# Four PSUM banks and 32-row strips for the spreads of a recurrence, bias and statistics moved off TensorE and VectorE

**Trace summary.** One profiled execution on the slowest core, in us unless ns is written; L12 is line 12 of the kernel. 1 busy time (PEld: TensorE's weight loads), 2 busy tenths in 40 slices (PEclk: granted clock), 3 DMA queues, 4 the chain that ended last, 5 costly groups with the idle time before them and its releaser, 6 DMA issues. The chain is left out here.

```text
span 865.4 us, 9401 instructions
## 1 busy us (share of the span) xinstructions
PE 824.2 (95%) x3154; PEld 422.1 (49%) x3154; DVE 552.7 (64%) x851; ACT 318.5 (37%) x548; POOL 487.3 (56%) x617
## 2 busy tenths in 40 slices
PE   2899999999999999998998999999999999999996
PEld 1334333323333333342446776666665767476644
DVE  2678888878888898898964426534544455342651
ACT  3314403423033321572474255225342425224314
POOL 1485868758672796578844347333652454334722
PEclk9899999999999999996998999999999999999998
DMA  9210000000000000011104000000000200200002
GB/s 357 93 50 2 0 1 0 1 0 1 1 0 1 0 1 1 3 47 51 46 25 154 0 14 12 25 1 14 13 1 0 86 13 2 73 1 13 12 1 97
DMA packets 10929, 26.19 MB, mean 30 GB/s; under 512 B 1154, under 2 KB 2178, under 8 KB 10500
## 3 DMA queue, kind: packets, MB, share of 16 engines
q1 hardware_dynamic: 10884, 25.61, 8.4%
HBM read 21.41 MB, written 4.19 MB: 30 GB/s over the span
## 5 line engine op out<-in xcount | busy, mean ns | idle before, releaser
L1236 POOL TENSOR_TENSOR St<-St,rT 128x512 f32<-128x512 f32 x128 | 151.6, 1201 | 54.7 <-DVE St L1042 45.6
L1042 DVE TENSOR_TENSOR_SCAN St<-dT,bank 128x512 f32<-128x512 f32 x128 | 152.7, 1210 | 3.9 <-PE bank L480 1.8
L467 PE MATMUL bank<-vT,c_sel_row 64*128 64x512 f32 x256 | 118.5, 653 | 7.1 <-DVE St L1042 7.1
L1236 POOL TENSOR_TENSOR xm<-xm,xnT 128x512 f32<-128x512 f32 x80 | 94.0, 1194 | 44.3 <-DVE xm L963 44.3
L738 ACT ACTIVATE AT<-bank,c_shrink 128x512 f32<-128x512 f32 (+3 forms) x128 | 59.6, 531 | 143.8 <-PE bank L584 143.8
L960 DVE TENSOR_TENSOR bank<-bank,kT 128x512 f32<-128x512 f32 x128 | 86.5, 689 | 32.5 <-PE bank L467 31.8
L1236 POOL TENSOR_TENSOR AT<-AT,c_causal 128x128 f32<-128x128 f32 x128 | 66.1, 540 | 66.9 <-ACT AT L738 66.1
L960 DVE TENSOR_TENSOR x<-bank,x 128x512 f32<-128x512 f32 x64 | 43.6, 686 | 62.1 <-PE bank L528 43.5
L467 PEld LDWEIGHTS bank<-vT,c_sel_row 64*128 64x128 f32 x256 | 34.1, 190 | 76.4 <-issue 39.3
L963 DVE SCALAR_TENSOR_TENSOR xm<-bank,vecs,delta 128x512 f32<-128x512 f32 x80 | 57.9, 740 | 18.8 <-PE bank L417 18.8
L738 ACT ACTIVATE xh<-x,sc 128x512 f32<-128x512 f32 x64 | 50.3, 814 | 36.0 <-POOL sc L1236 35.0
(11 more groups left out here) (151 smaller groups left out, 1545.2 us busy)
## 6 DMA issues: line engine op xcount, KB each, us to landing
grow_of<-c_in_grow SPq DMA_DIRECT2D x14, 256.0 KB, 3.0
x<-x_in SPq DMA_DIRECT2D x3, 1024.0 KB, 11.0
out<-x SPq DMA_DIRECT2D x3, 1024.0 KB, 4.7
w_wx<-w_in_wx SPq DMA_DIRECT2D x1, 1280.0 KB, 7.9
x<-x_in SPq DMA_DIRECT2D x2, 512.0 KB, 3.9
x<-w_in_wq SPq DMA_DIRECT2D x1, 1024.0 KB, 12.6
mish<-w_in_q_b SPq DMA_DIRECT2D x2, 512.0 KB, 3.7
mish<-w_in_k_b SPq DMA_DIRECT2D x2, 512.0 KB, 3.5
```

The costliest lines, as they stand in the source:

```text
L467: nc.tensor.matmul(dst[:], CA["sel_row"][rows, dv % 8, :], vT[turn_of(i, hf)][rows, :], start=True, stop=True)\
L1042: nc.vector.tensor_tensor_scan(St[:, m % RING, 1:T + 1], dT[turn_of(i, m // DV)][:], vb.bank(("vb", m, i))[:], 0.0, ALU.mult, ALU.add)\
L1236: nc.gpsimd.tensor_tensor(dst, a, b, op).then_inc(sig.sem, 1)
```

**Old kernel.**

| | before |
|---|---|
| time, median of 3 runs | 868.51 us (866.0 to 868.99) |
| the profiled execution's own time | 867.21 us |
| its span in the profile | 865.4 us |
| TensorE busy | 824.2 us (95%) |
| VectorE busy | 552.7 us (64%) |
| GpSimd busy | 487.3 us (56%) |
| ScalarE busy | 318.5 us (37%) |
| mean granted TensorE clock | 0.98 |

**Computes.**

```python
x = L0_attn_a_x
x = x + _L0_attn_a_ref(_layernorm(x, axis=-1), ...)   # recurrence, 16 heads of 16 x 16
x = x + _L0_ffn_ref(_layernorm(x, axis=-1), ...)
x = x + _L0_attn_b_ref(_layernorm(x, axis=-1), ...)   # retention, 8 heads of 64
x = x + _L0_ffn_ref(_layernorm(x, axis=-1), ...)

# in _L0_attn_a_ref, per batch row and head, over the 512 positions:
def step(S, inp):
    rt, kt, vt, dt = inp
    kv = kt[..., :, None] * vt[..., None, :]
    ot = jnp.einsum('bhk,bhkv->bhv', rt, S + bonus[None, :, :, None] * kv)
    S = dt[..., None] * S + kv
    return (S, ot)
...
on = (o - mean) * jax.lax.rsqrt(var + EPS) * ln_w + ln_b
o = on * g * jax.nn.sigmoid(g)
return o.reshape(b, t, VD) @ Wo

# in _L0_ffn_ref:
xn = layernorm(x, ln_gamma, ln_beta)
w_q = ternary_quantize(weight)
return jnp.einsum('bsi,oi->bso', xn, w_q) + bias
```

**Modification.** The spreads get four banks and all other products three; after the recurrence five banks serve scores and retention. A spread reads a 32-row strip, and successive steps lie on different strips. In TensorE's order the spreads stand in groups: before 57 alone, 21 of two, 3 of three and one of six; after 4 alone, 17 of two, 17 of three and 6 of four. The bias of the feed-forward is added to `x` by GpSimd behind the normalisation, without a product. Six of the sixteen normalisations take sum and squares on ScalarE, and two, the first and the last, are made in halves. The first shift of a row goes from VectorE to ScalarE and GpSimd, and gating from VectorE to ScalarE and GpSimd. The orders of all engines are written anew to suit.

```diff
-        bias_rows = sb("bias_rows", [P, H], F32R)
-        two_rows = sb("two_rows", [P, P], F32R)
+        bias_all = sb("bias_all", [P, H])
...
+        halved = [(NA, 0), (NF2, B - 1)]
+        by_sums = [(NA, 1), (NA, 2), (NA, 3), (NF1, 0), (NF1, 1), (NF1, 2)]
...
-        vb = Order(psum[3:6])
-        front = Order([psum[n] for n in (6, 0, 1, 2)])
...
-        late = Order(psum[3:6] + [scan_sum], after_scan)
+        N_VB = 4
+        vb = Order(psum[7 - N_VB:7])
+        front = Order(psum[0:7 - N_VB])
+        after_scan = [None] * N_VB + [(o_ready, B - 1, HF)]
+        for m in range(N_STEPS - N_VB, N_STEPS):
+            after_scan[((B - 1) * N_STEPS + m) % N_VB] = (state_ready, B - 1, m + 1)
+        late = Order(psum[7 - N_VB:7] + [scan_sum], after_scan)
...
             def spread(m, i):
                 hf, dv = m // DV, 4 * STRIP[m % 4] + m // 4 % 4
-                rows = (LO, UP)[dv // 8]
+                rows = slice(32 * (dv // 4), 32 * (dv // 4) + 32)
                 dst = vb.open(pe, ("vb", m, i), state_ready, i, m + 1)
...
-                nc.tensor.matmul(dst[:], two_rows[:], bias_rows[:], start=True, stop=False)
                 for c in range(CC):
...
-                    nc.tensor.matmul(dst[:], hi[:, c, t], wq[:, c, :], start=False, stop=False)
+                    nc.tensor.matmul(dst[:], hi[:, c, t], wq[:, c, :], start=(c == 0), stop=False)
...
+            def row_sum(norm, tt, i):
...
+                activation(xh[:, tt, :], x[:, i * TT + tt, :], ACT.Identity, norm.sum_ready, accum_out=mv[:, tt, 0:1])
+
+            def row_squares(norm, tt, i):
+                if tt == 0:
+                    act.wait_ge(norm.mean_ready.sem, norm.mean_ready.at(i - norm.first, 1))
+                activation(xh[:, tt, :], x[:, i * TT + tt, :], ACT.Square, norm.mv_ready, bias=sc[:, 1, tt:tt + 1], accum_out=mv[:, tt, 1:2])
...
+            def shift(c, i):
...
+                activation(xm[2][:, c, :], delta[:, c, :], ACT.Identity, xs_ready, scale=V["mu"][:, c:c + 1])
...
+            def add_lnb(hf, i):
+                act.wait_ge(on_ready.sem, on_ready.at(i, hf + 1))
+                activation(oc, oc, ACT.Identity, ob_ready, bias=V["lnb"][:, 0:1])
...
-            def shift(c, i):
...
-                stt(xm[2][:, c, :], delta[:, c, :], V["mu"][:, c:c + 1], xnT[:, c, 1:T + 1], ALU.mult, ALU.add, xx_ready)
...
+            def row_mean(norm, i):
...
+                tensor_tensor(sc[:, 1, :], mv[:, :, 0], minus_part[:], ALU.mult, norm.mean_ready)
...
+            def shift(c, i):
+                pool.wait_ge(xs_ready.sem, xs_ready.at(i, c + 1))
+                tensor_tensor(xm[2][:, c, :], xm[2][:, c, :], xnT[:, c, 1:T + 1], ALU.add, xx_ready)
+
+            def add_bias(norm, tt, i):
...
+                tensor_tensor(x[:, i * TT + tt, :], x[:, i * TT + tt, :], bias_all[:], ALU.add, norm.biased)
...
+            def times_gate(hf, i):
...
+                tensor_tensor(g, oc, g, ALU.mult, og_ready)
```

One stretch of TensorE's order, before and after:

```diff
-            spread(7, 0); low_rank(1, 1, (2, 3)); head_sums(0, 0); spread(8, 0); bonus(1, 0); spread(9, 0); mix(0, 0, 1)
-            mix(0, 1, 1); low_rank(0, 1, (0, 1)); spread(10, 0); low_rank(0, 1, (2, 3)); spread(11, 0); spread(12, 0)
...
+            mix(0, 0, 1); spread(10, 0); spread(11, 0); spread(12, 0); mix(0, 1, 1); low_rank(0, 1, (0, 1))
+            low_rank(0, 1, (2, 3)); head_sums(1, 0); mix(1, 0, 1); spread(13, 0); spread(14, 0); spread(15, 0)
```

More of the change, by code:

```diff
@@ L181, in __init__ @@
                 self.name, self.double = name, double
+                self.first = 1 if name == "a" else 0
                 self.stats_step = signal(name + "_stats_step", TT)
@@ L196, in hybrid_block, with sums_before, scale_done @@
                  (NF1, 3), (NB, 1), (NF2, 0), (NB, 2), (NF2, 1), (NB, 3), (NF2, 2), (NF2, 3)]
+        halved = [(NA, 0), (NF2, B - 1)]
+        by_sums = [(NA, 1), (NA, 2), (NA, 3), (NF1, 0), (NF1, 1), (NF1, 2)]
+        def sums_before(norm, i):
+            return sum(n is norm and row < i for n, row in by_sums)
+        def scale_done(norm, i):
+            return (norm.half_scale.sem, 2) if (norm, i) in halved else (norm.scale.sem, norm.scale.at(i - norm.first, 1))
         def norm_before(norm, i):
@@ L618, in _ @@
[L618 to L621, removed]
@@ L627, in _ @@
[L627 to L630, removed]
@@ L631, in _ @@
[L631 to L639, removed]
@@ new lines, in _ @@
+            project(1, 1, 0, (0, 1)); project(1, 1, 0, (2, 3)); project_low(0, (0, 1)); mix(4, 0, 0); project_low(0, (2, 3))
+            spread(0, 0); spread(1, 0); low_b(0, 0); mix(4, 1, 0); spread(2, 0); spread(3, 0); spread(4, 0); transpose_chunk(0, 1)
+            transpose_chunk(1, 1); transpose_chunk(2, 1); low_b(1, 0); project(4, 0, 0, (0, 1)); project(4, 0, 0, (2, 3))
+            transpose_chunk(3, 1); spread(5, 0); project(4, 1, 0, (0, 1)); spread(6, 0); spread(7, 0); spread(8, 0); spread(9, 0)
@@ new lines, in _ @@
+            project(0, 1, 1, (2, 3)); mix(2, 1, 1); spread(19, 0); spread(20, 0); spread(21, 0); spread(22, 0)
+            project(1, 0, 1, (0, 1)); head_sums(3, 0); project(1, 0, 1, (2, 3)); mix(3, 0, 1); spread(23, 0); spread(24, 0)
+            project(1, 1, 1, (0, 1)); mix(3, 1, 1); project(1, 1, 1, (2, 3)); head_sums(4, 0); mix(4, 0, 1); center(0, 0)
+            spread(25, 0); spread(26, 0); mix(4, 1, 1); project_low(1, (0, 1)); project_low(1, (2, 3)); transpose_chunk(0, 2)
+            spread(27, 0); spread(28, 0); spread(29, 0); transpose_chunk(1, 2); low_b(0, 1); head_sums(5, 0)
@@ new lines, in _ @@
+            transpose_chunk(2, 2); spread(30, 0); spread(31, 0); variance(0, 0); transpose_chunk(3, 2); project(4, 0, 1, (0, 1))
+            project(4, 0, 1, (2, 3)); spread(0, 1); spread(1, 1); spread(2, 1); spread(3, 1); head_sums(6, 0); low_b(1, 1)
+            project(4, 1, 1, (0, 1)); bonus(0, 1); project(4, 1, 1, (2, 3)); low_rank(1, 2, (0, 1)); spread(4, 1); spread(5, 1)
+            spread(6, 1); spread(7, 1); head_sums(7, 0); low_rank(1, 2, (2, 3)); low_rank(0, 2, (0, 1)); low_rank(0, 2, (2, 3))
@@ new lines, in _ @@
+            mix(0, 0, 2); spread(8, 1); spread(9, 1); spread(10, 1); head_sums(0, 1); center(1, 0); spread(11, 1); spread(12, 1)
+            bonus(1, 1); head_sums(1, 1); mix(0, 1, 2); low_rank(2, 2, (0, 1)); variance(1, 0); spread(13, 1); spread(14, 1)
+            project(0, 0, 2, (0, 1)); low_rank(2, 2, (2, 3)); project(0, 0, 2, (2, 3)); mix(1, 0, 2); spread(15, 1); spread(16, 1)
+            spread(17, 1); spread(18, 1); mix(1, 1, 2); head_sums(2, 1); project(0, 1, 2, (0, 1)); mix(2, 0, 2)
@@ new lines, in _ @@
+            project(0, 1, 2, (2, 3)); head_sums(3, 1); mix(2, 1, 2); spread(19, 1); spread(20, 1); spread(21, 1); mix(3, 0, 2)
+            project(1, 0, 2, (0, 1)); project(1, 0, 2, (2, 3)); mix(3, 1, 2); project_out(0, 0); project(1, 1, 2, (0, 1))
+            spread(22, 1); spread(23, 1); spread(24, 1); spread(25, 1); project(1, 1, 2, (2, 3)); mix(4, 0, 2); project_out(1, 0)
+            center(0, 1); head_sums(4, 1); mix(4, 1, 2); project_out(2, 0); spread(26, 1); spread(27, 1); spread(28, 1)
@@ new lines, in _ @@
+            project_low(2, (0, 1)); project_low(2, (2, 3)); transpose_chunk(0, 3); project_out(3, 0); low_b(0, 2); head_sums(5, 1)
+            spread(29, 1); spread(30, 1); spread(31, 1); transpose_chunk(1, 3); transpose_chunk(2, 3); variance(0, 1)
+            project(4, 0, 2, (0, 1)); spread(0, 2); spread(1, 2); spread(2, 2); transpose_chunk(3, 3); head_sums(6, 1)
+            project(4, 0, 2, (2, 3)); project(4, 1, 2, (0, 1)); project(4, 1, 2, (2, 3)); spread(3, 2); spread(4, 2); spread(5, 2)
@@ new lines, in _ @@
+            low_b(1, 2); head_sums(7, 1); low_rank(1, 3, (0, 1)); low_rank(1, 3, (2, 3)); bonus(0, 2); spread(6, 2); spread(7, 2)
+            spread(8, 2); center(1, 1); mix(0, 0, 3); head_sums(0, 2); spread(9, 2); spread(10, 2); mix(0, 1, 3)
+            low_rank(0, 3, (0, 1)); bonus(1, 2); low_rank(0, 3, (2, 3)); spread(11, 2); spread(12, 2); spread(13, 2)
+            low_rank(2, 3, (0, 1)); low_rank(2, 3, (2, 3)); head_sums(1, 2); mix(1, 0, 3); variance(1, 1); spread(14, 2)
+            spread(15, 2); spread(16, 2); project(0, 0, 3, (0, 1)); project(0, 0, 3, (2, 3)); head_sums(2, 2); mix(1, 1, 3)
@@ new lines, in _ @@
+            spread(17, 2); project(0, 1, 3, (0, 1)); mix(2, 0, 3); project(0, 1, 3, (2, 3)); spread(18, 2); spread(19, 2)
+            spread(20, 2); mix(2, 1, 3); head_sums(3, 2); project(1, 0, 3, (0, 1)); project_out(0, 1); project(1, 0, 3, (2, 3))
+            spread(21, 2); spread(22, 2); spread(23, 2); spread(24, 2); mix(3, 0, 3); project(1, 1, 3, (0, 1))
+            project(1, 1, 3, (2, 3)); mix(3, 1, 3); project_out(1, 1); spread(25, 2); spread(26, 2); spread(27, 2)
+            head_sums(4, 2); mix(4, 0, 3); project_low(3, (0, 1)); project_out(2, 1); project_low(3, (2, 3)); project_out(3, 1)
@@ new lines, in _ @@
```

(129 more changed lines are left out.)

607 lines of the change are left out of this document (270 added, 337 removed).

**Predicted.** The prediction took TensorE to bound the kernel nearly everywhere. From 868.5 us it took 45 for spreads, 13 for bias products and 3 for halved normalisations, and added 15 for waits: 822 us, range 796 to 848.

**Outcome.** The edit saved 5.7% of the run time.

The changed kernel takes 818.77 us (median, 816.18 to 820.49) against 867.87 us for the kernel before in the same comparison: ratio 0.9434, interval 0.9399 to 0.9468, 49.1 us less. The profiled execution's span is 814.3 us. The prediction was 822 us, within 796 to 848.

What follows compares the result with a forecast made beforehand.

Steps and rivals of the forecast that it cites:

- TensorE bounds the recurrence and its savings become time: Between 40 and 430 us TensorE is busy 380.3 of 390 us; what leaves it leaves the time, until another engine takes over.
- The saving of 45 us by the spreads: First stage: 128 products cost 118.5 us; in 44 groups, some broken, about 65 to 70 starts or 73 us.
- The bias term: Feed-forward: the bias products leave TensorE, 15.5 us, of which perhaps 13 count as saved.
- The halved normalisations: At the two ends of the kernel: normalising in halves saves some 3 us.
- The charge of 15 us for closer engines and three banks: Added time: waits that TensorE hid appear, and products other than spreads wait for evictions with only three banks; 15 us together.
- The loads that it rests on: First stage, busy time after the change: TensorE about 332 us, GpSimd about 317, VectorE about 297, all three close.
- the prediction's case of a slower kernel: Groups stay broken, saving nothing; three banks make second-stage products wait some 40 us: 880 us; chance of slower 0.06.

**Why the prediction was right, and which of its terms missed.**

**The main cause.** The kernel went from 867.9 to 818.8 us because spreads, the products that copy one value row over the partitions of its heads, now run side by side on different 32-row strips of TensorE's array, which was and is busy 95% of the span. The changed kernel with every spread sent to the same 64-row half, so that no two run side by side, took 871.9 us: 53.2 us more, no better than the kernel before (ratio 1.0051, interval 1.0033 to 1.0068). The 53.2 us are the worth of all overlap among spreads; the kernel before had a part of it in pairs. The clock is not the cause: span times granted clock is 798.2 us against 848.0 before, medians over several executions. Four spreads take 1.33 us together and 3.70 us one after another. The Trainium skill, page "TensorE: Matmul & The Clock Gate", Part 3, gives a speedup of 3.07 for four row tiles; here the rows give 3.70 / 1.33 = 2.8.

**How much of this came by the order, the fourth bank and the strips** is shown for the strips alone: with the spreads in the new groups, but on 64-row halves, the kernel took 832.7 us, 14.0 more. The new strips in the old order made the kernel before slower, 879.4 us against 867.6. The new order with three banks for the spreads was not tried, so whether the fourth bank is needed stays open.

**That TensorE bounds the recurrence and its savings become time** held: over the kernel its busy time fell by 52.6 us and the span by 51.1.

**The saving of 45 us by the spreads** was of the right size, by a count that was off twice. The prediction had 44 groups, some of them broken by waits, so 65 to 70 starts for 73 us (which is 65 at 1.12 us; 70 would be 78). TensorE's order has 48 groups, and few break: 8 of the 48 last over 1.4 us, and all take 62.0 us, 1.3 us each. So 56.5 us of busy time went, not 45. But the recurrence shortened by 43.4 us, since its whole TensorE time fell by only 38.5: part of the old spreads' time had been shared with 64-row products on the other half, and more feed-forward and output products now lie inside the stretch. And some of the 43.4 is the clock: the kernel before ran near the end of its recurrence at 0.50 from 400 to 410 us, 6.8 us not granted in all, and the changed one at 1.00 throughout. That the 45 us and the 43.4 lie so close is partly luck.

**The bias term failed.** The prediction let 13 of the bias products' 15.5 us count. With a product of the same size put back in front of each sum the kernel took 823.8 us, 5.0 more (7.4 with the difference in clock taken out). A group's busy time is not what its removal gives: TensorE's busy time rose by 10.2 us and not by 15.5, some of that is a lower clock in the execution profiled, and 3.5 us fell in waits that TensorE had anyway.

**The halved normalisations** were to give 3 us; the marks show at most 1.7 and may show none. The first scan starts at 69.7 us against 69.1. At the end it is 24.4 us from the start of the last addition before the last normalisation to the end of the kernel, against 26.1 before (789.9 to 814.3, 839.3 to 865.4): 1.7 us less, of which five bias products that stood there and are gone have a part. TensorE waits 4.9 us for the second half's normalisation, which ScalarE runs only behind the first half's copies. No run isolated this term.

**The charge of 15 us for closer engines and three banks** was not split by a run. The loads that it rests on were forecast from 40 us to the end of the recurrence; there TensorE was busy 341.8 us (forecast 332), VectorE 313.5 (297) and GpSimd 302.3 (317), of 348.5.

```profile
40.00:388.50 348.50, 341.81 (x1242) 120.65 (x1242) 313.52 (x385) 175.23 (x300) 302.27 (x276) 1.00 0.03 11
```

So VectorE gave up some 19 us in that stretch, not 36; over the whole kernel it gave up 34.2. What its slack was worth is measured: with VectorE's busy time raised by 33.0 us, nearly to that of the kernel before, the changed kernel took 833.1 us, 14.4 more. After the recurrence TensorE's idle time rose from 13.5 to 19.3 us, small beside the 40 us that the prediction's case of a slower kernel put there.

**The sum came out within 3.2 us** because misses cancelled: the bias and the halved ends gave some 9 to 11 us less than counted, so the spreads less the charge must have given 42 to 44 us in place of 45 - 15 = 30. Whether the saving was too small or the charge too large in this, no run tells. The mechanism, TensorE time freed by running spreads side by side, is shown; the nearness of the sum is luck.

**What to carry to other kernels.**

Where products contract over few rows and TensorE is the limit, put consecutive ones on different strips and issue them together: here groups of up to four on 32-row strips brought the 128 products that spread value rows from 118.5 to 62.0 us, groups on 64-row halves alone to 79.1, and 32-row strips in the old order, with 63 of them alone, made the kernel 1.4% slower. Price a removal by what lies beside it, not by the group's busy time. Leave the engine that frees the banks some slack, or the groups will wait for it. And before two times are compared, set span times granted clock beside them: here it tells a loss of clock from a loss of overlap.

**What the runs showed of the hardware that was not expected.**

The granted clock fell to half, 1.2 of 2.4 GHz, while the profile shows TensorE busy without a gap. With the spreads one by one on a single 32-row strip, the clock was 1.00 from 108 to 112 us, about half from 112 to 116 after three spreads in a row (2.84 us), and 1.00 again from 116, with TensorE busy 2.00 us in each stretch of 2 us; the four records of one kind of 128-row product took 3.45 us there against 1.93 a little later. With the spreads one by one on a 64-row half, and the same orders, the mean clock from 70 to 390 us was 1.00 and the kernel took 871.9 us in place of 897.8. The Trainium skill, page "TensorE: Matmul & The Clock Gate", Part 1, puts the low state behind idleness; here it came with no idle time that the profile shows, and the measurement decides. Why it fell is not shown. Lone 32-row spreads in the old order also met the low state, there behind 1.7 us of idle time: it lasted on through a stretch at 0.50 with TensorE busy 10.00 of 10.00 us, and the kernel took 879.4 us against 867.6.

A 64-row product can also run beside one of another kind: a spread on one half and a product of the token mixing on the other started 0.01 us apart in the kernel before, and over its trace such pairs of records share 36.5 us. So its lone spreads had not all been alone. With the spreads on 32 rows this sharing is gone: in the changed kernel, and in the old order with 32-row strips, no spread shares more than 0.07 us with a 64-row product.
